# Attention kernel on one core: feature layout, time of the sums' copies, and how banks are opened

**Trace summary.** One profiled execution on the slowest core, in us unless ns is written; L12 is line 12 of the kernel. 1 busy time (PEld: TensorE's weight loads), 2 busy tenths in 40 slices (PEclk: granted clock), 3 DMA queues, 4 the chain that ended last, 5 costly groups with the idle time before them and its releaser, 6 DMA issues. The chain is left out here.

```text
span 2778.9 us, 114965 instructions
## 1 busy us (share of the span) xinstructions
PE 2595.8 (93%) x49857; PEld 2047.8 (74%) x49857; DVE 2195.7 (79%) x8059; ACT 1539.3 (55%) x1622; POOL 151.9 (5%) x267
## 2 busy tenths in 40 slices
PE   4669989989989989999899899699999999999999
PEld 4559989989989989999899899544444444444444
DVE  5769989989989999989999999886555556555554
ACT  3469979989989989979979999321000000000000
POOL 1101100001001001000111000000000000000000
PEclk9779999999999999999999999799999999999999
DMA  7967646656656656656656412200000000000000
GB/s 113 155 136 123 100 83 106 102 100 99 103 100 95 103 105 99 99 100 93 100 106 96 74 48 62 104 1 1 0 0 0 0 0 1 31 1 30 0 31 15
DMA packets 79298, 188.62 MB, mean 68 GB/s; under 512 B 8544, under 2 KB 17760, under 8 KB 79200
## 3 DMA queue, kind: packets, MB, share of 16 engines
q0 software_dynamic: 36864, 67.13, 25.5%
q1 hardware_dynamic: 42336, 120.41, 13.3%
HBM read 371.66 MB, written 17.17 MB: 140 GB/s over the span
## 5 line engine op out<-in xcount | busy, mean ns | idle before, releaser
L575 ACT ACTIVATE MK<-SN,TB 128x1024 fp8e5<-128x1024 f32 x1328 | 1388.8, 1139 | 27.8 <-DMA SN<-srow 23.8
L511 PE MATMUL acc<-XR,MK 128*128 128x66 f16 x32768 | 1039.8, 195 | 1.4 <-issue 1.0
L511 PEld LDWEIGHTS acc<-XR,MK 128*128 128x128 fp8e5 x32768 | 1028.8, 98 | 1.6 <-issue 1.6
L820 PE MATMUL sum<-ED,HS 128*128 128x512 fp8e5 x4096 | 893.4, 380 | 0.7 <-issue 0.4
L963 DVE TENSOR_SCALAR ED<-PK 128x128 uint16 (+1 forms) x4096 | 461.8, 187 | 376.0 <-PE sum L820 376.0
L820 PEld LDWEIGHTS sum<-ED,HS 128*128 128x128 f16 x4096 | 401.3, 98 | 481.7 <-issue 7.8
L634 DVE TENSOR_TENSOR MK<-MK,AU 128x1536 uint16<-128x1536 uint16 x512 | 486.7, 951 | 54.2 <-ACT MK L575 54.1
L621 DVE TENSOR_SCALAR MK<-SN,NT 128x1024 fp8e5<-128x1024 f32 x720 | 520.3, 747 | 11.7 <-DMA SN<-srow 11.7
L511 PE MATMUL acc<-XR,AU 128*128 128x99 f16 x8192 | 400.9, 211 | 18.8 <-DMA XR<-xs 13.2
L511 PEld LDWEIGHTS acc<-XR,AU 128*128 128x128 fp8e5 x8192 | 385.8, 99 | 28.7 <-issue 21.9
L116 POOL DMA_DIRECT2D CA<-in_adj x256 | 150.3, 589 | 1370.1 <-PE PKP L131 1363.4
(11 more groups left out here) (118 smaller groups left out, 687.7 us busy)
## 6 DMA issues: line engine op xcount, KB each, us to landing
XR<-xs SPq DMA_DIRECT2D x128, 528.0 KB, 3.7
CA<-in_adj POOLq DMA_DIRECT2D x256, 256.0 KB, 10.0
SN<-srow SPq DMA_DIRECT2D x8, 2048.0 KB, 14.2
xs<-X SPq DMA_DIRECT2D x4, 2112.0 KB, 15.5
PK<-in_x SPq DMA_DIRECT2D x8, 512.0 KB, 12.0
XG<-in_x SPq DMA_DIRECT2D x8, 512.0 KB, 5.8
x<-XG SPq DMA_DIRECT2D x8, 512.0 KB, 6.6
H1T<-x SPq DMA_DIRECT2D x8, 512.0 KB, 6.8
```

Of the source, the lines that this page charges most:

```text
L511: return pe.matmul(acc[:, bank, col:col + rhs.free_size()], lhs, rhs, start=False, stop=False, skip_group_check=True)
L575: c = act.activation(MK[:, n % MASKS, h, :], SN[:, g % 2, h, :], ACT.Relu, bias=TB[:, n, h:h + 1], scale=BIG, saturate=False)
L820: mm = pe.matmul(acc[m][:], HS[:, n, part, :], edges, start=(n == 0 and part == 0), stop=(n == NB - 1 and part == 1))
```

**Starting point.**

| what | before |
|---|---|
| time, median of 3 | 2780.52 us (2779.11 to 2781.48) |
| profiled execution: time, span | 2780.72 us, 2778.9 us |
| TensorE busy in the span | 2595.8 us (93%) |
| VectorE busy in the span | 2195.7 us (79%) |
| ScalarE busy in the span | 1539.3 us (55%) |
| mean granted TensorE clock | 0.971 of full speed |
| 600 to 800 us (inside attention): TensorE, VectorE, ScalarE busy | 192.63, 189.13, 175.55 us |

**Task.**

```python
h = jnp.maximum(_layernorm(x), 0.0)
# L0: attention, 4 heads of 32 features
hh = jnp.einsum('ni,hid->hnd', h, W)
s_dst = jnp.einsum('hnd,hd->hn', hh, a[:, :d, 0])
s_src = jnp.einsum('hnd,hd->hn', hh, a[:, d:, 0])
energy = leaky_relu(s_src[:, :, None] + s_dst[:, None, :], 0.2)
energy = jnp.where(adj[None] > 0, energy, NEG_INF)
x = x + reshape(einsum('hij,hjd->hid', softmax(energy), hh))
# L1: two layers of relu(h @ w_self.T + (A @ h) @ w_neigh.T)
h = jnp.maximum(_layernorm(x), 0.0)
x = x + layer(layer(h, ws0, wn0), ws1, wn1)
```

**Modification.** Each source block's features get a new layout of 728 columns instead of 528: the features below the bend of three heads, which the edges' products read, stand once more by themselves (high part, rest), so that every product reads one contiguous stretch; the fourth head's pairs stand side by side. The input stage writes that layout with more and smaller copies, in two buffers of 16 blocks instead of four, with waits for the stores. In the attention stage the copies of the sums move from block 3 of the next group to the group's end (on ScalarE, behind its first comparison of the next group); a bank is opened by a product of 8 columns instead of 512; two ANDs of a block become one over four heads, and its XOR comes behind the next block's comparison.

```diff
@@ -59,13 +59,18 @@
 H1MAX = 2.0 ** 15
 SLOTS = 4
 MASKS = 8
-EARLY = 3
 CHUNK = 4
 GW = PLANES * P
 XH = HEADS - 1
 AW = XH * HC
 SLOTW = 2 * HC
 PLANEW = AW + 5 * SLOTW
+
+
+EDGE_X = (0, AW + 1)
+HEAD_X = 2 * (AW + 1)
+PAIR_X = (HEAD_X + 2 * XH * SLOTW, HEAD_X + 2 * XH * SLOTW + SLOTW)
+XW = PAIR_X[1] + SLOTW
 ACC_BANKS = 7
 
 
@@ -150,7 +155,7 @@
         space = mem["PK"][:, 1:OCT].rearrange("p u q w -> p (u q w)").bitcast(F32)
         XQ = space[:, 0:NB * D].rearrange("p (q d) -> p q d", d=D)
         FULL = space[:, NB * D:NB * D + 2 * NB * HC].rearrange("p (i q h c) -> p i q h c", i=2, h=HEADS, c=HC)
-        X = sb("X", [P, NB, 2, HEADS, 2 * HC], F16)
+        X = sb("X", [P, 2, 16, XW], F16)
         HF = sb("HF", [P, NB, PC], F32)
         MV = sb("MV", [P, NB, 2], F32)
         ST = sb("ST", [P, 4, 6], F32)
@@ -193,7 +198,17 @@
         maxima, all_max, neg_max, scales = sem("maxima"), sem("all_max"), sem("neg_max"), sem("scales")
         row_args, exps, full, hi_done = sem("row_args"), sem("exps"), sem("full"), sem("hi_done")
         lo_done, mean_ps, largest = sem("lo_done"), sem("mean_ps"), sem("largest")
-        xs_out = sem("xs_out")
+        xs_out, edges_hi, edges_lo = sem("xs_out"), sem("edges_hi"), sem("edges_lo")
+        pads = sem("pads")
+
+        def parts_of(k, c, part):
+
+            heads = X[:, k % 2, :, HEAD_X:PAIR_X[0]].rearrange("p q (h i x) -> p q h i x", i=2, x=SLOTW)
+            return (heads[:, :, :, part, c * HC:c * HC + HC],
+                    X[:, k % 2, :, PAIR_X[c] + part * HC:PAIR_X[c] + part * HC + HC])
+
+        def edges_at(k, part):
+            return X[:, k % 2, :, EDGE_X[part]:EDGE_X[part] + AW].rearrange("p q (h c) -> p q h c", c=HC)
         x_q = x.rearrange("(u p b) d -> u p b d", u=OCT, b=PLANES)
         block = ctx.enter_context(nc.Block())
 
@@ -214,9 +229,10 @@
             for half in range(2):
                 sp.dma_start(rows[half], SR[:, half, :]).then_inc(sr_out, 16)
             for k in range(HEADS):
-                sp.wait_ge(lo_done, 2 * k + 2)
+                sp.wait_ge(pads, 2)
+                sp.wait_ge(edges_lo, k + 1)
                 sp.dma_start(xs_dram[4 * k:4 * k + 4].rearrange("m p x -> p m x"),
-                             X[:, 16 * k:16 * k + 16].rearrange("p (m n) i h x -> p m (n i h x)", n=CHUNK)).then_inc(xs_out, 16)
+                             X[:, k % 2].rearrange("p (m n) x -> p m (n x)", n=CHUNK)).then_inc(xs_out, 16)
             sp.wait_ge(sr_out, 32)
             sp.wait_ge(xs_out, 64)
 
@@ -300,12 +316,25 @@
                 act.activation(AB[:].rearrange("p q (h c) -> p q h c", c=2)[:, :, :, c], Y[:, c], ACT.Exp) \
                    .then_inc(exps, 1)
 
+            def edges_low(k):
+                act.wait_ge(lo_done, 2 * k + 2)
+                act.copy(edges_at(k, 1), parts_of(k, 1, 1)[0]).then_inc(edges_lo, 1)
+
             for j in range(2 * HEADS):
                 k, c = j // 2, j % 2
                 act.wait_ge(full, j + 1)
-                act.copy(X[:, 16 * k:16 * k + 16, 0, :, c * HC:(c + 1) * HC], FULL[:, j % 2]).then_inc(hi_done, 1)
+                if c == 0 and k > 1:
+                    act.wait_ge(xs_out, 16 * k - 16)
+                hi = parts_of(k, c, 0)
+                act.copy(hi[1], FULL[:, j % 2, :, XH])
+                act.copy(hi[0], FULL[:, j % 2, :, 0:XH]).then_inc(hi_done, 1)
+                if c == 0 and k > 0:
+                    edges_low(k - 1)
+                if c == 1:
+                    act.copy(edges_at(k, 0), FULL[:, j % 2, :, 0:XH]).then_inc(edges_hi, 1)
                 if j in (2, 4, 6):
                     packing.keep(act, 4 + j // 2, 0, 32 + 4 * j)
+            edges_low(HEADS - 1)
 
         @block.gpsimd
         def _(pool):
@@ -313,6 +342,8 @@
             pool.memset(ABL[:], 0.0).then_inc(w_mem, 1)
             pool.memset(ONES[:], 1.0).then_inc(w_mem, 1)
             pool.memset(EPSC[:], EPS).then_inc(w_mem, 1)
+            for part in range(2):
+                pool.memset(X[:, :, :, EDGE_X[part] + AW:EDGE_X[part] + AW + 1], 0.0).then_inc(pads, 1)
             for T in range(5):
                 packing.load_tile(pool, T)
             pool.wait_ge(maxima, 2)
@@ -410,6 +441,9 @@
                     k, c = j // 2, j % 2
                     if j >= 2:
                         dve.wait_ge(lo_done, j - 1)
+                        dve.wait_ge(hi_done, j - 1)
+                    if j >= 3:
+                        dve.wait_ge(edges_hi, (j - 1) // 2)
                     dve.tensor_tensor(FULL[:, j % 2],
                                       HF[:, 16 * k:16 * k + 16, 0:HEADS * HC].rearrange("p q (h c) -> p q h c", c=HC),
                                       EB[:, c, 16 * k:16 * k + 16, :].unsqueeze(3).broadcast_to([P, 16, HEADS, HC]), ALU.mult) \
@@ -417,8 +451,9 @@
                 if j >= 1:
                     k, c = (j - 1) // 2, (j - 1) % 2
                     dve.wait_ge(hi_done, j)
-                    dve.tensor_tensor(X[:, 16 * k:16 * k + 16, 1, :, c * HC:(c + 1) * HC], FULL[:, (j - 1) % 2],
-                                      X[:, 16 * k:16 * k + 16, 0, :, c * HC:(c + 1) * HC], ALU.subtract).then_inc(lo_done, 1)
+                    hi, lo = parts_of(k, c, 0), parts_of(k, c, 1)
+                    dve.tensor_tensor(lo[1], FULL[:, (j - 1) % 2, :, XH], hi[1], ALU.subtract)
+                    dve.tensor_tensor(lo[0], FULL[:, (j - 1) % 2, :, 0:XH], hi[0], ALU.subtract).then_inc(lo_done, 1)
             dve.wait_ge(mean_ps, 1)
             dve.tensor_scalar(MEAN[:].rearrange("p (h c) -> p h c", c=HD),
                               PT[:, 0, 0:D].rearrange("p (h c) -> p h c", c=HD), 1.0 / N, None, ALU.mult)
@@ -434,8 +469,8 @@
         AU = sb("AU", [P, 2, CHUNK, PLANES, QW], U16)
         MK = sb("MK", [P, MASKS, HEADS + 1, GW], F8)
         SN = sb("SN", [P, 2, HEADS, GW], F32)
-        X = sb("XR", [P, TURN, 2, HEADS, 2 * HC], F16)
-        ZERO = sb("ZERO", [P, 512], F16)
+        X = sb("XR", [P, TURN, XW], F16)
+        ZERO = sb("ZERO", [P, P], F16)
         EV = sb("EV", [P, PLANES, PLANEW], F32)
         XG = sb("XG", [P, HEADS, PLANES, HD], F32)
         SM = sb("SM", [P, 2, PLANES, HEADS], F32)
@@ -473,7 +508,7 @@
 
                 if m > 1:
                     sp.wait_ge(masks_free, MASKS + CHUNK * (m - 1))
-                sp.dma_start(X[:, m % 2 * CHUNK:m % 2 * CHUNK + CHUNK].rearrange("p n i h x -> p (n i h x)"),
+                sp.dma_start(X[:, m % 2 * CHUNK:m % 2 * CHUNK + CHUNK].rearrange("p n x -> p (n x)"),
                              xs_dram[m % (NB // CHUNK)]).then_inc(x_in[m % 2], 16)
 
             def load_x(u):
@@ -506,25 +541,25 @@
 
         @block.tensor
         def _(pe):
-            def add_to(place, lhs, rhs):
+            def add_to(place, lhs, s, at, width):
                 bank, col = place
-                return pe.matmul(acc[:, bank, col:col + rhs.free_size()], lhs, rhs, start=False, stop=False,
+                return pe.matmul(acc[:, bank, col:col + width], lhs, X[:, s, at:at + width], start=False, stop=False,
                                  skip_group_check=True)
 
             def edges_of(s, k):
 
                 edges = AU[:, s // CHUNK, s % CHUNK, k, :].bitcast(F8)
-                add_to(home(k)[0], edges, X[:, s, 0, 0:XH, HC:2 * HC])
-                return add_to(home(k)[0], edges, X[:, s, 1, 0:XH, HC:2 * HC])
+                add_to(home(k)[0], edges, s, EDGE_X[0], AW)
+                return add_to(home(k)[0], edges, s, EDGE_X[1], AW)
 
             def heads_of(s, k):
                 slots = home(k)[1]
                 for h in range(XH):
                     mask = MK[:, s, h, k * P:(k + 1) * P]
-                    add_to(slots[h], mask, X[:, s, 0, h, :])
-                    add_to(slots[h], mask, X[:, s, 1, h, :])
-                add_to(slots[3], MK[:, s, XH, k * P:(k + 1) * P], X[:, s, :, XH, 0:HC])
-                return add_to(slots[4], MK[:, s, HEADS, k * P:(k + 1) * P], X[:, s, :, XH, HC:2 * HC])
+                    for part in range(2):
+                        add_to(slots[h], mask, s, HEAD_X + (2 * h + part) * SLOTW, SLOTW)
+                add_to(slots[3], MK[:, s, XH, k * P:(k + 1) * P], s, PAIR_X[0], SLOTW)
+                return add_to(slots[4], MK[:, s, HEADS, k * P:(k + 1) * P], s, PAIR_X[1], SLOTW)
 
             def turn(i, packs):
                 for c in range(2):
@@ -548,10 +583,11 @@
 
             def clear(g):
 
+
                 pe.wait_ge(ev_dve, g * 5 + 5)
                 pe.sem_inc(waited, 1)
                 for bank in range(ACC_BANKS):
-                    pe.matmul(acc[:, bank, :], ZERO[:, 0:P], ZERO[:], start=True, stop=False, skip_group_check=True)
+                    pe.matmul(acc[:, bank, 0:8], ZERO[:], ZERO[:, 0:8], start=True, stop=False, skip_group_check=True)
 
             pe.sem_inc(masks_free, MASKS)
             pe.wait_ge(zero_set, 1)
@@ -590,7 +626,7 @@
             for g in range(OCT):
                 for n in range(NB):
```

(34 more changed lines are left out.)

**Effect.** The kernel needs nearly the same time, 0.29% less.

The changed kernel takes 2770.97 us (median of 11, 2770.21 to 2774.5) against 2779.4 us for the kernel before (11 runs): a ratio of 0.9971, with a 95% interval of 0.9962 to 0.998. It is faster by 0.3%; the forecast was 1.3%. The profiled execution took 2771.6 us, with a span of 2769.8 us against 2778.9 us.

What follows compares the result with a forecast made beforehand. The prediction took VectorE and TensorE as almost equally loaded in the attention stage, with TensorE idling at group ends. From 2780 us it took 48 for seven groups and added 12 for input: 2744 us, range 2708 to 2788.

Steps and rivals of the forecast that it cites:

- The sum: Whole kernel: 2780 us less about 48 us over seven groups, plus 12 us of input, giving 2744 us.
- TensorE's idle time at the group's end would mostly go: Attention stage, group ends: about 5 of 7 us of TensorE's idle time removed per group, copies still taking some 2 us.
- 2.5 us of wide opening products: Attention stage, start of a group: 2.5 us of wide opening products removed per group.
- merging two ANDs would spare VectorE some 0.1 us per block: Attention stage, VectorE: some 0.1 us saved per block from merging two ANDs of 0.43 and 0.95 us.
- the longer stores in two buffers would cost the input stage 10 to 15 us: Input stage: feature store 38% larger, through two buffers instead of four, adds about 10 to 15 us, all on the path.
- contiguous reads would save TensorE 3 to 5 us per group: Attention stage, TensorE: 3 to 5 us saved per group if split reads cost what the edges' 48 against 32 ns suggests.
- the lack of masks in stock would cost 4 us per group: Attention stage, group start: without masks in stock VectorE paces TensorE through the blocks carrying the epilogue, costing 4 us.
- The way to a slower kernel that was named: Contiguous reads gain nothing, both engines start groups empty: 206 us groups, last 10 us longer, 12 us input; 2803 us; slower 0.10.
- A group of 206 us: Attention stage: the time a group was taken to need from one bank opening to the next, about 206 us.
- the terms per group: Attention stage: idle time, opening products, split reads and merged ANDs, less 4 us for missing masks; 6 or 7 us left.

**Why the prediction failed.**

Here edge products are the two products of a block and plane that read the edges (99 columns each), head products the eight that read the masks (66 columns each), and an opening the seven products of zeros with which a group of the attention stage starts.

The main cause of the measured outcome: the copies at the group's end, the small openings and the merged AND together took off 39 us (with the old layout put back the kernel took 2740.5 us against 2779.9), and the new layout gave 30.5 us of that back. The layout's loss has two parts of like size: about 13 us of longer input stage, and head products that became slower, which cost 17 us that a mere swap of their order returned (2753.8 us against 2771.0). The sum had 48 us of gain in seven groups and nothing in the last; measured were 26.7 us of gain and 6.8 us of loss.

- That TensorE's idle time at the group's end would mostly go, about 5 of 7 us per group, and with it 2.5 us of wide opening products: right. Idle time fell from 7.0 to 1.4 us per opening, and the seven products of an opening from 2.94 to about 0.5 us. What the prediction did not name is the clock: after 7.0 us of idle time the granted clock was 0.50 (1.2 GHz), so that 512 columns took 427 ns where the same width takes 216 ns at 1.00 in the graph stage. By estimate that is 1.5 of the 2.94 us. After 1.4 us of idle time the clock stayed at 1.00 at five of seven openings. No run tells what narrow openings alone, behind 7 us of idle time, would have saved.
- That merging two ANDs would spare VectorE some 0.1 us per block: right (0.95 and 0.42 us became 1.22), but in seven of eight groups VectorE was not the slower engine.
- That the longer stores in two buffers would cost the input stage 10 to 15 us: right. The first opening moved from 149.5 to 162.0 us, and ScalarE waited 8.0 and 7.3 us for stores.
- That contiguous reads would save TensorE 3 to 5 us per group: wrong, and the step that failed. It took the edge products' 48 against the head products' 32 ns as a price for split reads. But 48 to 32 is just the ratio of 99 to 66 columns, so these rows held no excess that could be saved. Per group the 4096 head products cost 0.87 ns more each, 3.6 us, and the 1024 edge products 0.7 ns less, 0.7 us: a loss of 2.9 us in place of a gain of 3 to 5. The price of a split was small: head products took 31.04 ns in the old layout, with two of eight split, and 31.05 ns in the new one with the order swapped and none split. Edge products took 45.7 ns in three pieces and 44.1 ns in one piece that starts on the next multiple of 16 bytes; in both comparisons the addresses differ too. What did cost was the order of the reads in the new layout: with six of eight head products beginning in the 16 bytes in which the one before had ended the mean was 31.91 ns, and 31.05 with the same bytes in another order.
- That the lack of masks in stock would cost 4 us per group: too high for the seven groups, where TensorE was the slower engine. It waited for masks for 3.8 us in all seven together. Their length fell by 3.8 us each (26.7 over seven); idle time and openings gave 8.0 each, the products took back 2.9, so about 1.3 us each are left for these waits and all else. In the last group, which has no packing products, the mechanism was right: TensorE waited 6.8 us for masks, the head products cost it some 3 us more, and the stretch to the end of the copies grew by 6.8 us, where the sum had put about nothing.
- The way to a slower kernel that was named, contiguous reads of no use, VectorE idle through the end of a group and TensorE then starved by 8 us, held in part: the reads did worse than nothing, and VectorE stood idle for some 6 us at each group's end. But TensorE came near to starving by 8 us only in the last group (6.8 us).
- Two readings of the rows were loose. A group of 206 us is a mean that includes the first, of 223 us; the others took 202.5 to 203.6. And the terms per group add up to 6.5 to 8.5 us, of which 6 or 7 were carried on.

The Trainium skill, in "SBUF — State Buffer", section "Specifications (TRN2)", tells of 16-byte lines in SBUF, of which each needs at least two hits for full bandwidth, with a penalty for each crossing to a new one. A split into runs of 66 bytes would by that cost little, and the traces agree: 31.04 ns with splits, 31.05 without.

What stays open: whether the shared 16 bytes are themselves the cause, or another property of reads that follow each other so closely. The runs show it in the mean, for one engine and one pair of shapes; with the order swapped, two of eight head products still took 34.6 and 34.9 ns without sharing any. The copies, the small openings and the merged AND were not run one by one, so their shares of the 39 us aren't known.

**What to carry to other kernels.**

When many small products read neighbouring stretches of one tile, put them far enough apart, or order them so that none starts in the 16 bytes in which the last one ended; here a pitch of 72 columns in place of 66, or a changed order of sums, was worth 17 to 26 us of 2771. Read which of two almost equally loaded engines is the bound from a stretch in which one of them does less (here the last group, without packing), and price a layout by what it adds to its producer: 38% more stored bytes through half as many buffers cost nearly as much as the slower reads. Taking idle time out of a boundary by emptying the stock in front of it is paid where the producer of that stock is the slower engine.

**What the runs showed of the hardware.**

- Head products of 66 columns never started closer than about 29.2 ns apart on average in any place, at a granted clock of 1.00, the level of 2.4 GHz; 66 columns alone would by estimate be 27.8 ns (512 columns took 216 ns in the graph stage). On top of that came extra time in a pattern: with aligned starts at a pitch of 72 columns most spacings were 29 or 35 ns (a mean of 31.10), with starts 4 bytes behind they were 29 or 32 to 33 ns (a mean of 30.75). That starts off a multiple of 16 bytes were the faster ones was not expected: 2744.6 against 2751.3 us. No run explains it.
- An opening product of 8 columns opened a whole bank for sums that go on in all its columns, at about 0.5 us for seven banks in place of 2.94.
- Idle time at a boundary also cost clock. After 7.0 us without work TensorE's granted clock was 0.50 (1.2 GHz) at each of seven openings, and 64 edge products behind one of them took 4.08 us in place of 3.09; after 1.4 us it stayed at 1.00 at five of seven.
